# Expert outputs of a mixture-of-experts kernel stored by indirect DMA on GpSimd instead of plain DMA on SyncE, with six output buffers and the scan written over its decays

## What was changed

- A table `s_stT` gives every slot its row in `out_all`: its own number for a filled slot, an index out of bounds for an empty one. GpSimd stores each output block by an indirect DMA with that table; rows out of bounds are skipped. `out_all` is declared as U32 of half the width, with the same bytes.
- GpSimd's order becomes, for each unit, the store of unit r - 5, and at each expert's start then its down weights, the gather of the expert after the next, and the gate and up weights of the next.
- SyncE stores no outputs; its loads of the scan's inputs follow one another, each behind its own waits.
- The scan writes its result over its decays instead of into a buffer of its own; ScalarE waits, before it refills a decay buffer, until the product with C (and, in the first half of a channel group's tokens, the copy of the carry) has read it. The space gives two more output buffers, six in all.
- `s_cnt` is packed to four values an expert.

```diff
--- before.py
+++ after.py
@@ -174,7 +174,7 @@
     mxT_d = dram_t("mxT_d", (D, L), BF16)
     v_d = dram_t("v_d", (L, D), BF16)
     xnT_d = dram_t("xnT_d", (4 * 128, 4096), BF16)
-    out_all = dram_t("out_all", (E * CAP, D), BF16)
+    out_all = dram_t("out_all", (E * CAP, D // 2), U32)
     L_d = dram_t("L_d", (D, L))
     tw_bf = dram_t("tw_bf", (NTW * 128, 1024), BF16)
     egu_bf = dram_t("egu_bf", (len(PRE) * 128, 8192), BF16)
@@ -226,7 +226,8 @@
     s_w8 = small("s_w8", (128, NO * 8))
     s_cry = small("s_cry", (128, 128))
     s_sg = small("s_sg", (128, NO))
-    s_cnt = small("s_cnt", (128, 8 * E), U32)
+    s_cnt = small("s_cnt", (128, 4 * E), U32)
+    s_stT = small("s_stT", (128, 4 * E), U32)
     s_rs = small("s_rs", (128, 2 * NO))
     s_rstd = s_rs[:, 0:NO]
     s_s2 = s_rs[:, NO:2 * NO]
@@ -552,7 +553,7 @@
     s_bC = [A.f32(1024) for _ in range(2)]
     s_dA = [A.f32(1024) for _ in range(4)]
     s_X = [A.f32(1024) for _ in range(2)]
-    s_hh = A.f32(1024)
+    s_eout = [A.bf(1024) for _ in range(2)]
     at_mxo = A.off
     s_mxo = [A.bf(1024) for _ in range(2)]
 
@@ -586,6 +587,7 @@
     s_tmpu = A.u32(NO * 8)
     s_ixf = A.f32(NO * 8)
     s_pf = s_rep
+    s_row = Region(ar, EB + 21504, 512).f32(512)
     s_vw = Region(ar, EB + 8192, 4096).bf(8, D)
     s_xs = [Region(ar, EB + q, 2048).f32(2048) for q in (23552, 21504)]
 
@@ -601,10 +603,10 @@
     s_braw = [Region(ar, EB + q, 2048).bf(4, 1024) for q in (23552, 12288)]
     s_bufT = [Region(ar, EB + q, 2048).bf(8, 512) for q in (14336, 16384)]
     s_eact = [Region(ar, EB + q, 1024).bf(4, 512) for q in (18432, 19456)]
-    s_eout = [Region(ar, EB + q, 512).bf(1024) for q in (20480, 20992, 21504, 23040)]
+    s_eout += [Region(ar, EB + q, 512).bf(1024) for q in (20480, 20992, 21504, 23040)]
     s_es1 = [Region(ar, EB + q, 512).f32(512) for q in (22016, 22528)]
     s_gtT = Region(ar, EB + 25600, 256).u32(256)
-    NEO = 4
+    NEO = 6
 
 
     NU = 4 * E
@@ -726,6 +728,14 @@
                 src = egu_bf[PRE.index(ex) * 128:(PRE.index(ex) + 1) * 128, :].rearrange("p (c f) -> p c f", c=8)
             g.dma_start(out=s_wg[ex % 2], in_=src).then_inc(S(f"wg_in{ex % 2}"), 16)
 
+        def load_wd(g, ex):
+            if ex >= 2:
+                g.wait_ge(S("ed_pe"), 8 * (ex - 1))
+            src = din["edown_w"][ex]
+            if ex in PRE:
+                src = edown_bf[PRE.index(ex) * 128:(PRE.index(ex) + 1) * 128, :].rearrange("p (c f) -> p c f", c=4)
+            g.dma_start(out=s_wd[ex % 2], in_=src).then_inc(S(f"wd_in{ex % 2}"), 16)
+
         def gather(g, last, ex):
             if ex >= 2:
                 g.wait_ge(S("et_pe"), 4 * (ex - 1))
@@ -777,7 +787,10 @@
             if nn == 0:
                 a.wait_ge(S(f"L_in{g}"), 16 * (ph + 1))
             if r >= 4:
-                a.wait_ge(S("scan_h"), r - 3)
+                a.wait_ge(S("scan_hy"), r - 3)
+                last = scan_step(r - 4)
+                if last[1] == 0:
+                    a.wait_ge(S("scan_cry"), 64 * (last[0] // 2) + (r - 4) % 64 + 1)
             a.activation(s_dA[r % 4], s_L[:, g, :], AF.Exp, scale=s_expA[:, col:col + 1]).then_inc(S("scan_dA"), 1)
 
         def mixed(a, ph, g):
@@ -849,13 +862,14 @@
             if ph % 2 == 0 and st:
                 v.wait_ge(S("scan_cry"), 64 * (ph // 2) + st % 64)
             init = 0.0 if c2 == 0 else s_cry[:, col:col + 1]
-            v.tensor_tensor_scan(s_hh, s_dA[st % 4], s_X[st % 2], init, OP.mult, OP.add).then_inc(S("scan_h"), 1)
+            h = s_dA[st % 4]
+            v.tensor_tensor_scan(h, s_dA[st % 4], s_X[st % 2], init, OP.mult, OP.add).then_inc(S("scan_h"), 1)
             if early:
                 scan_xB(v, st + 1)
             v.wait_ge(S("scan_h"), st + 1)
-            v.tensor_tensor(s_X[st % 2], s_hh, s_bC[st // 4 % 2], OP.mult).then_inc(S("scan_hy"), 1)
+            v.tensor_tensor(s_X[st % 2], h, s_bC[st // 4 % 2], OP.mult).then_inc(S("scan_hy"), 1)
             if c2 == 0:
-                v.tensor_copy(s_cry[:, col:col + 1], s_hh[:, 1023:1024]).then_inc(S("scan_cry"), 1)
+                v.tensor_copy(s_cry[:, col:col + 1], h[:, 1023:1024]).then_inc(S("scan_cry"), 1)
             else:
                 v.wait_ge(S("scan_cry"), 64 * (ph // 2 + 1))
             if r is not None and r:
@@ -881,17 +895,9 @@
                     else:
                         store_dn(s, i - 1)
             store_dn(s, NO - 1)
-            load_at = {}
             for ph in range(1, 4):
                 for g in range(4):
-                    load_at.setdefault(unit_of[64 * ph - 4 + g] - 5, []).append((ph, g))
-            for q in range(NU):
-                s.wait_ge(S("eo_act"), 2 * (q + 1))
-                s.dma_start(out=out_all[q * 128:(q + 1) * 128, :], in_=s_eout[q % NEO]).then_inc(S(f"eo_out{q % NEO}"), 16)
-                for ph, g in load_at.get(q, []):
                     load_uL(s, ph, g)
-            for p in range(NEO):
-                s.wait_ge(S(f"eo_out{p}"), 16 * len(range(p, NU, NEO)))
             for p in range(2):
                 s.wait_ge(S(f"bo_out{p}"), 16 * NO)
 
@@ -969,17 +975,23 @@
             down_done(g)
             g.memset(s_braw[1], 0.0).then_inc(S("zero_pool"), 1)
             g.wait_ge(S("zero_pool"), 4)
-            for ex in range(E):
-                if ex + 1 < E:
-                    gather(g, last, ex + 1)
-                if ex:
-                    load_wg(g, ex)
-                if ex >= 2:
-                    g.wait_ge(S("ed_pe"), 8 * (ex - 1))
-                src = din["edown_w"][ex]
-                if ex in PRE:
-                    src = edown_bf[PRE.index(ex) * 128:(PRE.index(ex) + 1) * 128, :].rearrange("p (c f) -> p c f", c=4)
-                g.dma_start(out=s_wd[ex % 2], in_=src).then_inc(S(f"wd_in{ex % 2}"), 16)
+            gather(g, last, 1)
+            lasts = g.to_reg(E * CAP - 1)
+            for r in range(NU + 5):
+                ex, ic = divmod(r, 4)
+                if r >= 5:
+                    q = r - 5
+                    g.wait_ge(S("eo_act"), 2 * (q + 1))
+                    g.indirect_dma_start(out_all, IndirectOffsetOnAxis(s_stT[:, q:q + 1], 0), s_eout[q % NEO].bitcast(U32), None,
+                                         bounds_check=lasts, oob_is_err=False).then_inc(S(f"eo_out{q % NEO}"), 16)
+                if ic == 0 and ex < E:
+                    load_wd(g, ex)
+                    if ex + 2 < E:
+                        gather(g, last, ex + 2)
+                    if ex + 1 < E:
+                        load_wg(g, ex + 1)
+            for p in range(NEO):
+                g.wait_ge(S(f"eo_out{p}"), 16 * len(range(p, NU, NEO)))
             g.wait_ge(S("wcast"), 16 * NTW)
 
         @block.tensor
@@ -1077,7 +1089,7 @@
             shape = [[t.shape_register(4 * k + f) for f in range(4)] for k in range(3)]
 
             def counts(ex):
-                t.reg_load(regs, s_cnt[0:1, 8 * ex:8 * ex + 4])
+                t.reg_load(regs, s_cnt[0:1, 4 * ex:4 * ex + 4])
                 rest = [(one, one)] * 3
                 t.move_shape(shape[ex % 3][0:4], [[(one, regs[f])] + rest for f in range(4)])
 
@@ -1238,7 +1250,7 @@
                     v.tensor_tensor(s_sc[0], s_sc[0], pb[6][:, 0:E], OP.min).then_inc(chain, 1)
                     n += 1
                     v.wait_ge(chain, n)
-                    cnt8 = s_cnt.rearrange("p (e f) -> p e f", f=8)
+                    cnt8 = s_cnt.rearrange("p (e f) -> p e f", f=4)
                     v.tensor_scalar(cnt8[:, :, 0], s_sc[0], 16.0, None, OP.max).then_inc(chain, 1)
                     n += 1
                     for q in range(1, 4):
@@ -1298,7 +1310,13 @@
                                         OP.is_equal, OP.mult).then_inc(S("one_dve"), 1)
                 elif what == "TE":
                     v.wait_ge(S("tt_pe"), 128)
-                    v.tensor_scalar(s_gtT, pb[6][:, 0:256], float(L), None, OP.add).then_inc(S("route_dve"), 1)
+                    v.tensor_scalar(s_gtT, pb[6][:, 0:256], float(L), None, OP.add)
+                    v.tensor_scalar(s_row[:, 0:256], s_iotc, 128.0, s_tokv[:, 0:1], OP.mult, OP.add).then_inc(chain, 1)
+                    v.tensor_scalar(s_row[:, 256:512], pb[6][:, 0:256], 0.0, DROP + L, OP.is_ge, OP.mult).then_inc(chain, 1)
+                    n += 2
+                    v.wait_ge(chain, n)
+                    v.scalar_tensor_tensor(s_stT[:, :], s_row[:, 256:512], float(L), s_row[:, 0:256],
+                                           OP.add, OP.add).then_inc(S("route_dve"), 1)
                 elif what == "FW":
                     v.wait_ge(S("e8_act"), 1)
                     v.reciprocal(s_ws, s_ws).then_inc(chain, 1)
@@ -1523,7 +1541,7 @@
             for m in range(8 * NO):
                 if m >= NCR:
                     p.wait_ge(S("job_pe"), job["C", ((m - NCR) // 8, 1)] + 1)
-                p.indirect_dma_start(s_crow[m % NCR], None, out_all, IndirectOffsetOnAxis(s_gx[:, m:m + 1], 0),
```

(1 more changed line is left out.)

## What the kernel has to compute

```python
# attention half: selective scan (s6), then gated attention
dA = jnp.exp(dt_t[..., None] * A)            # A is (D, 16)
h  = dA * h + (dt_t * u_t)[..., None] * B_t[:, None, :]
y  = jnp.einsum('bdn,bn->bd', h, C_t)
...
# feed-forward half: T = 16384 tokens, E = 64 experts, TOP_K = 8, CAPACITY = 512
w, idx = jax.lax.top_k(probs, TOP_K)
e_flat = idx.reshape(-1)
onehot = jax.nn.one_hot(e_flat, E, dtype=jnp.int32)
pos  = jnp.take_along_axis(jnp.cumsum(onehot, axis=0) - 1, e_flat[:, None], axis=1)[:, 0]
slot = jnp.minimum(pos, CAPACITY)
buf  = jnp.zeros((E, CAPACITY + 1, H), x.dtype).at[e_flat, slot].set(x[tok])
gu_e = jnp.einsum('ech,ehf->ecf', buf, expert_gate_up_w)
act  = _silu(gu_e[..., :I]) * gu_e[..., I:]
out_e = jnp.einsum('eci,eih->ech', act, expert_down_w)
y = out_e[e_flat, slot] * w_flat[:, None]
y = jnp.where((pos < CAPACITY)[:, None], y, 0).reshape(T, TOP_K, H).sum(axis=1)
```

## Baseline

| what | value |
|---|---|
| median of 3 runs | 3010.36 us (3004.34 to 3066.01) |
| profiled execution, its time | 3007.84 us |
| its span, slowest core (core 1) | 3006.0 us |
| spans of the cores 0 to 7 | 2981.8, 3006.0, 2903.8, 2914.2, 2953.9, 2987.8, 2943.4, 3002.7 us |
| granted TensorE clock, cores 0 to 7 | 0.853, 0.840, 0.721, 0.715, 0.718, 0.715, 0.721, 0.711 |
| core 1 busy: PE, DVE, ACT, POOL | 2083.2 (69%), 2192.2 (73%), 1750.0 (58%), 909.1 us (30%) |
| core 1 DMA | 522.27 MB, mean 174 GB/s |

### One profiled run, no edit

One profiled execution on the slowest core, in us unless ns is written; L12 is line 12 of the kernel. 1 busy time (PEld: TensorE's weight loads), 2 busy tenths in 40 slices (PEclk: granted clock), 3 DMA queues, 4 the chain that ended last, 5 costly groups with the idle time before them and its releaser, 6 DMA issues. The chain is left out here.

```text
span 3006.0 us, 37373 instructions; the slowest of 8 cores (2903.8 to 3006.0 us)
## 1 busy us (share of the span) xinstructions
PE 2083.2 (69%) x14014; PEld 1220.4 (41%) x14077; DVE 2192.2 (73%) x3108; ACT 1750.0 (58%) x2253; POOL 909.1 (30%) x761
## 2 busy tenths in 40 slices
PE   3526667898877566776657766755766763699998
PEld 2313333443334344554434544434554442244443
DVE  4538855776697599898879888868888984446444
ACT  3737721223427587887868888857887783224321
POOL 0014411102124223333333345423332322734223
PEclk8757878999898788888878888777888876799999
DMA  8480279979947989999989999898899997555544
GB/s 214 184 210 19 65 178 132 125 142 124 127 110 154 205 204 190 200 208 194 211 213 200 204 192 192 205 216 172 200 198 199 188 202 238 168 183 170 161 127 127
DMA packets 175142, 522.27 MB, mean 174 GB/s; under 512 B 39674, under 2 KB 44410, under 8 KB 155746
## 3 DMA queue, kind: packets, MB, share of 16 engines
q0 software_dynamic: 80384, 335.29, 61.3%
q1 hardware_dynamic: 84786, 166.77, 16.4%
q10 hardware_dynamic: 9792, 17.83, 1.8%
HBM read 727.08 MB, written 144.97 MB: 290 GB/s over the span
## 5 line engine op out<-in xcount | busy, mean ns | idle before, releaser
L1101 PE MATMUL sco<-ar 128*128 128x0 bf16 (+1 forms) x4096 | 587.5, 307 | 208.9 <-DMA ar<-egu_w 146.2
L1101 PEld LDWEIGHTS sco<-ar 128*128 128x128 bf16 x4096 | 444.5, 111 | 313.2 <-issue 149.2
L734 POOL DMA_INDIRECT ar<-xn_own_d,ar x256 | 476.1, 1860 | 102.2 <-issue 61.9
L1116 PE MATMUL pb<-ar 128*128 128x0 bf16 (+1 forms) x2048 | 343.3, 302 | 58.4 <-ACT ar L1184 35.5
L839 DVE TENSOR_TENSOR ar<-ar 128x1024 f32<-128x1024 f32 x256 | 308.0, 1203 | 83.2 <-ACT ar L773 82.6
L1184 ACT CAST ar<-pb 128x512 bf16<-128x512 f32 x512 | 282.3, 600 | 97.3 <-PE pb L1116 96.3
L781 ACT ACTIVATE ar<-ar,s_expA 128x1024 f32<-128x1024 f32 x256 | 281.6, 1142 | 97.9 <-DMA ar<-L_d 80.5
L856 DVE TENSOR_TENSOR ar<-ar 128x1024 f32<-128x1024 f32 x256 | 311.6, 1217 | 0.6
L864 DVE TENSOR_TENSOR ar<-ar 128x1024 f32<-128x1024 f32 x256 | 311.9, 1218 | 0.0
L765 PE MATMUL pb<-ar,s_sel 96*128 96x512 bf16 x256 | 111.1, 434 | 288.7 <-ACT ar L773 272.2
L852 DVE TENSOR_TENSOR_SCAN ar<-ar,s_cry 128x1024 f32<-128x1024 f32 x128 | 300.0, 2343 | 0.2
(11 more groups left out here) (223 smaller groups left out, 3149.5 us busy)
## 6 DMA issues: line engine op xcount, KB each, us to landing
ar<-egu_w POOLq DMA_DIRECT2D x58, 2048.0 KB, 19.4
out_all<-ar SPq DMA_DIRECT2D x256, 256.0 KB, 14.0
ar<-edown_w POOLq DMA_DIRECT2D x58, 1024.0 KB, 12.7
ar<-sgu_w POOLq DMA_DIRECT2D x32, 512.0 KB, 12.4
egu_bf<-egu_w POOLq DMA_DIRECT2D x48, 256.0 KB, 14.5
ar<-egu_bf POOLq DMA_DIRECT2D x6, 2048.0 KB, 14.7
ar<-tw_bf ACTq DMA_DIRECT2D x36, 256.0 KB, 2.9
tw_bf<-tail_w POOLq DMA_DIRECT2D x33, 256.0 KB, 15.5
```

Of the source, the lines that this page charges most:

```text
L734: g.indirect_dma_start(s_braw[ex % 2][:, sb, :], None, xn_own_d, IndirectOffsetOnAxis(s_gtT[:, gc:gc + 1], 0), bounds_check=last, oob_is_e ...
L1101: mm = t.matmul(out, s_wg[ex % 2][:, h, m * 512 + ic * 128:m * 512 + (ic + 1) * 128], rows, start=(h == 0), stop=(h == 7))
L1116: mm = t.matmul(out, s_eact[e % 2][:, i, ic * 128:(ic + 1) * 128], cols, start=(i == 0), stop=(i == 3))
```

## Timing with the edit

Change in run time: +1.0%.

With the change the kernel took 3060.41 us in the median of 14 runs (3028.93 to 3117.41), the kernel before 3042.71 us in 14 runs beside them (3004.34 to 3084.34). The ratio is 1.0102, 95% interval 1.0058 to 1.0145: about 1% slower, within 2%. The profiled execution took 3024.09 us, with a span of 3022.3 us on core 7; core 1 took 3018.0 us. The forecast was 2958 us, 1.7% faster.

What follows compares the result with a forecast made beforehand. In the expert stage the DMA engines and VectorE were taken as nearly full. Gains of 40 us from DMA relief and 20 from scan loads, less 8 for GpSimd, gave 3010 - 52 = 2958 us, range 2895 to 3050.

Steps and rivals of the forecast that it cites:

- The DMA engines are nearly full, and skipping empty slots frees them: Expert stage: queues take 78.9% and 14.9% of the DMA engines; relief could give 88 us, 40 us taken because of VectorE.
- the sum: Whole kernel: 40 us of DMA relief plus 20 for the scan loads, less 8 for GpSimd: 3010 - 52 = 2958 us.
- The scan's input loads gain 20 us outside the store queue: Expert stage: these loads no longer wait behind stores; ScalarE lost 59.0 us to them, 20 us taken for the path.
- About 2 us for the store and 2 us for the eviction stand ahead of each weight load: GpSimd, expert stage: these precede each weight load, but the previous load is mostly still in flight; 8 us lost.
- Mostly in flight: GpSimd's weight loads: the previous load is mostly still under way during the added store and eviction, so only 8 us lost.
- VectorE's floor is near, busy 96% on core 7: Expert stage, core 7: VectorE works 191.4 of 200 us, leaving little over, so 40 of a possible 88 us taken.
- The strongest way to the other side: Software queue: stores queue behind weights, each costs GpSimd 4 us, 2 us more for each of 64 experts: 3140 us; slower 0.17.
- The scan over its decays costs nothing: VectorE's scan: a decay buffer is freed about two VectorE operations later; four buffers cover that, no time charged.

## Review

### Why the prediction was wrong: the store that stands ahead of each weight load

The forecast was 2958 us instead of 3010 us, 1.7% faster; the kernel came out 1.0% slower. The main cause of the 1.0% is the place of one of GpSimd's four stores per expert. At each expert's start GpSimd waits until ScalarE has evicted a down product, makes the descriptors of its store, and only then issues the down weights, the gathers, and the gate and up weights. With these loads moved ahead of that store, and nothing else changed, the kernel took 2950.11 and 2959.28 us where the kernel before took 3009.1 to 3021.2 us beside it: the change turned from 1.0% slower to 1.8% faster. In the profiled executions core 7 fell from 3022.3 to 2957.5 us. The forecast had priced the delay at 8 us in all; taking most of it away gave 64.8 us on core 7.

Step by step:

- **The DMA engines are nearly full, and skipping empty slots frees them: right.** The DMA share of core 7 fell from 0.93 to 0.74 in a window of the stage. With a table that skips nothing core 7 took 3072.6 us instead of 3022.3, so the skipping itself is worth 50 us there between these two executions; the sum had 40 us for it.
- **The scan's input loads gain 20 us outside the store queue: ScalarE's wait fell, a gain of 20 us is not shown.** ScalarE's wait for them fell from 59.0 to 17.8 us on core 1. But VectorE, at the same changes of inputs, waits for a Silu that ScalarE does there, and this wait fell only from 52.3 to 45.2 us on core 1 and from 33.3 to 29.1 on core 7. That is 4 to 7 us on the busiest engine.
- **About 2 us for the store and 2 us for the eviction stand ahead of each weight load, but the previous load is mostly still in flight, so 8 us in all: this step failed.** The store took 1.8 to 1.9 us, as said. The eviction ended 3.6 us (core 1) and 4.4 us (core 7) after the product instead of 2, because ScalarE has other work in its own order first, in one case a table load of 1.28 us and a Silu of 0.60 us. It had been so before the change (3.3 and 4.6 us), when no load waited for it. Together the down weights went out 5.8 and 6.7 us after the product, where it had been 0.3 us.
- **Why that lag was not hidden.** "Mostly in flight" was a true reading of the kernel before: at the issue of the down weights the software queue had weight packets (of 8 KB or more) under way for 49 of 59 experts on core 7 and 45 on core 1. After the change it had them for 27 and 25, with the loads first for 44 and 48. The lag used up the overlap that had been seen. From expert 3 to expert 61 the queue of core 7 was without any weight packet for 137 us before the change and for 302 us after it: part of the DMA time that skipping had freed stood empty ahead of the loads. With the loads first it was 198 us. TensorE's wait for gate and up weights on core 7 rose from 116.9 to 170.0 us; with the loads first it is 63.7 us. VectorE's wait for the rows that TensorE spreads for the scan went the same way: 40.7, 67.4, 30.9 us.
- **VectorE's floor is near, busy 96% on core 7: read from a single window of 200 us.** From 1000 to 2400 us core 7's VectorE was busy 1268.95 of 1400 us before the change, 91%, so more time stood open to gain, and to lose, than the forecast allowed.
- **The strongest way to the other side was named, but priced wrongly.** It had every weight load start late and 2 us more for each expert, 3140 us. On core 7 an expert became 24.05 - 23.39 = 0.66 us longer, not 2. The stores did not take 4 us each, but 1.8 in the mean, and later loads were in use sooner after their issue (16.3 instead of 20.2 us on core 7): in the kernel before, with only the wait for the eviction added ahead of the loads, the lag grew to 4.8 us on core 7, the expert by 0.89 us, and the time to 3030.98 and 3044.0 us, from 3009.5.
- **The scan over its decays costs nothing: right.** With the stores back on SyncE and all else kept the kernel took 3010.78 and 3011.48 us against 3009.5 us.

The spans of core 7 thus add up as follows: 3009.0 us with plain stores on SyncE; 63.6 more with indirect stores of all rows (3072.6), the late loads and the store traffic in one software queue together; 50.3 less by skipping (3022.3); 64.8 less by issuing the loads first (2957.5). Each term is a difference of two single executions, and core 7 of one and the same kernel differed by 25 us between two of them (3042.2 and 3017.2 us), so the terms are good to some tens of us. The last span is 45 us below the 3002.7 us of the kernel before, close to the 52 us that the forecast had for the change; that closeness confirms none of its terms. How the 63.6 us divide between late loads and the shared queue was not measured alone. VectorE is the busiest engine with the loads first: from 1000 to 2400 us on core 7 it is busy 1311.17 of 1400 us, against 1268.95 before and 1239.91 after the change.

The trace agrees with the Trainium skill, DMA: Bandwidth & Descriptors, "Anatomy of one DMA — SWDGE (gpsimd) path", by which a DMA's semaphore wait is served on the sequencer that issues it, before dispatch, and the DMA engines only consume their queues. In this kernel the store's wait for the eviction held back a weight load that did not need it.

### To carry to other kernels

A DMA issue inherits every wait ahead of it in its engine's order, so before a store is moved to the queue that loads weights, look for the load behind it and what that load fed: order the loads that a full pipeline needs first and the stores, whose buffers have slack, after them. The wait itself is read on the producer's engine: count what ScalarE does between the product and the eviction, not the eviction alone. And an overlap that a trace shows ("the last load is still in flight") holds only for a lag shorter than that overlap, which is a number to be read before it is relied on.

### What the runs showed of the hardware

An indirect DMA of 128 rows took GpSimd from 1.0 to 4.2 us, and the length goes with what VectorE does beside it. Core 7 before the change, the gathers of the expert stage and those of the tail (duration ns, min/median/max):

```profile
L734 POOL DMA_INDIRECT ar<-xn_own_d,ar x256: 994/1891/4167, 973.7 to 2428.9; - x128
```

```profile
L1526 POOL DMA_INDIRECT ar<-out_all,s_gx x128: 992/998/1499, 2579.4 to 2981.2; - x128
```

In the expert stage a gather beside a VectorE that was idle for its first microsecond took 1.01 us in the mean (9 of them), one beside a VectorE busy for all of it 1.90 us (235). It is the kind of operation that counts. In the tail, 11 gathers that started with 0.19 us left of a VectorE operation with both inputs in SBUF took 1.06 us, and 5 with 0.30 us left took 1.17 us. But 14 that started with 0.50 us left of an operation with one input in PSUM took 1.00 us, as beside an idle VectorE. So a gather that meets a two-input operation lasts until 0.8 to 0.9 us after its end, or after the end of a second one that follows at once: gathers of 3.6 us began with 0.6 us left of the addition to the scan's output and lasted over the whole scan behind it, 2.3 us. The Trainium skill, SBUF — State Buffer, "SBUF: two separate sides", has GpSimd and VectorE lock a shared port pair for a whole instruction, and counts VectorE operations with two SBUF inputs among those that do so against a GpSimd operation that reads SBUF. The trace agrees for the indirect DMAs, which read their row table from SBUF. GpSimd's plain weight loads do not show it: issued beside the same VectorE operations, the 58 of down weights took 0.53 to 0.61 us. No run here changed VectorE's operations to test it.

The stores, skipped rows or not, behave alike:

```profile
L985 POOL DMA_INDIRECT out_all<-ar,s_stT x256: 977/1678/4149, 1024.1 to 2523.3; - x128
```

That is core 7 of the changed kernel, where nearly all rows are skipped. With a table that skips none the median there is 1666 ns: a row left out spares the DMA engines, not GpSimd.
